# The history stage of a fused attention and MoE kernel: chunks of 512 tokens instead of 256, and a new order of TensorE's work

### Which function is being tuned?

```python
# history attention: features, a scalar weight per token, and the weighted sum over all tokens
eh = _gelu(_ln(historical_data @ hist_W + hist_b, hist_ln_g, hist_ln_b))   # 256 -> 512 features
aw = _gelu(eh @ ctx_W1 + ctx_b1) @ ctx_W2 + ctx_b2                         # 512 -> 128 -> 1
aw = jax.nn.softmax(aw, axis=1)
cc = jnp.sum(eh * aw, axis=1)
...
# fourth block, on the same tokens: keys, which are its values too
kp = (k @ Wq.T + bq).reshape(b, s, H, E)
vp = (v @ Wq.T + bq).reshape(b, s, H, E)
```

### Which lines change?

Chunks are 512 tokens wide (24 of 512 and one of 256). Each of the four projection products of a chunk now fills a bank of its own (0 to 3), and there is only one set of them: product c of chunk n + 1 waits until `normalise(n, c)` has read its bank. `normed`, `hc_raw`, `hc_low`, `k_full`, `k_high` and `k_low` are single buffers; `hc_high` and `eh` stay double. Keys have banks 6 and 7, W1 and W2 share bank 5. The deviation chain of chunk n runs inside iteration n, and all four W1 products, of chunk n - 1, stand ahead of the transposes that spread the deviation of chunk n; behind these stand only the eight transposes of the values. ScalarE alternates the features of chunk n - 1 with the squares of chunk n. In the iterations in which a group of 2048 tokens is exponentiated (`late`), the high part of the next chunk goes ahead of the last square, and the copies of the keys go behind `widen`. The weighted sums are two in an iteration.

```diff
-CH = 256
-NCH = S // CH
-HB = CH // 2
-PW = 2 * CH
-NP = -(-NCH // 2)
-GC = 8
-GP = GC // 2
+CH = 512
+NCH = -(-S // CH)
+GC = 4
 GW = GC * CH
-GROUPS = [(8 * g, 8 * g + 8) for g in range(5)] + [(40, 44), (44, 48), (48, 49)]
+GROUPS = [(4 * g, 4 * g + 4) for g in range(5)] + [(20, 22), (22, 24), (24, 25)]
 NGR = len(GROUPS)
 STEADY = 5
-FRONT_SLOT = 12
+FRONT_SLOT = 6
+SUM_LAG = GC + 3
+KT = CH // P
...
-        hc_raw = sb("hc_raw", [P, 2, KD, CH], scope=la)
+        hc_raw = sb("hc_raw", [P, KD, CH], scope=la)
+        hc_low = sb("hc_low", [P, KD, CH], F32R, scope=la)
         hc_high = sb("hc_high", [P, 2, KD, CH], F32R, scope=la)
-        hc_low = sb("hc_low", [P, 2, KD, CH], F32R, scope=la)
         square = sb("square", [P, CT, CH], scope=la)
...
-        normed = sb("normed", [P, 2, CT, PW], scope=la)
+        normed = sb("normed", [P, CT, CH], scope=la)
...
             def load_chunk(n):
 
-                wait_at(sp, h_low, n - 1)
-                sp.dma_start(hc_raw[:, n % 2], hist_src[:, :, n * CH:(n + 1) * CH]).then_inc(h_loaded[n % 2], 16)
+                wait_at(sp, h_low, KD * n)
+                width = chunk_width(n)
+                sp.dma_start(hc_raw[:, :, 0:width], hist_src[:, :, n * CH:n * CH + width]).then_inc(h_loaded, 16)
...
-            def project(n, half):
-                b = n % 2
-                if half == 0:
-                    pe.wait_ge(h_low, n + 1)
-                wait_at(pe, h_nm, CT * (n - 2) + 2 * half + 2)
-                for c in (2 * half, 2 * half + 1):
+            def project(n):
+                b, width = n % 2, chunk_width(n)
+                for c in range(CT):
                     cols = slice(c * P, (c + 1) * P)
-                    last = product(bank[:, 2 * b + half, (c % 2) * CH:(c % 2 + 1) * CH],
-                                   [(w[:, k, cols], v[:, b, k]) for k in range(KD)
-                                    for w, v in ((w_high, hc_high), (w_low, hc_high), (w_high, hc_low))])
-                last.then_inc(h_proj, 1)
+                    wait_at(pe, h_nm, CT * (n - 1) + c + 1)
+                    if c == 0:
+                        pe.wait_ge(h_high, n + 1)
+                    for k in range(KD):
+                        for w in (w_high, w_low):
+                            nc.tensor.matmul(bank[:, c, 0:width], w[:, k, cols], hc_high[:, b, k, 0:width],
+                                             start=(k == 0 and w is w_high), stop=False)
+                    for k in range(KD):
+                        if c == 0:
+                            pe.wait_ge(h_low, KD * n + k + 1)
+                        last = nc.tensor.matmul(bank[:, c, 0:width], w_high[:, k, cols], hc_low[:, k, 0:width],
+                                                start=False, stop=(k == KD - 1))
+                    last.then_inc(h_proj, 1)
 
             def mean_square(n):
                 pe.wait_ge(h_add1, n + 1)
-                wait_at(pe, h_ve, n)
                 wait_at(pe, h_rw, n)
-                for s in range(2):
-                    last = nc.tensor.transpose(bank[:, 4, CH + s * HB:CH + (s + 1) * HB],
-                                               square1[:, s * HB:(s + 1) * HB], ident)
+                for t in range(chunk_width(n) // P):
+                    last = nc.tensor.transpose(bank[:, 4, t * P:(t + 1) * P], square1[:, t * P:(t + 1) * P], ident)
                 last.then_inc(h_ms, 1)
 
             def spread_rstd(n):
                 pe.wait_ge(h_rs, n + 1)
-                wait_at(pe, h_rw, n)
-                for s in range(2):
-                    last = nc.tensor.transpose(bank[:, 4, s * HB:(s + 1) * HB], h_rstd[:, s:s + 1].broadcast_to([P, P]),
+                for t in range(chunk_width(n) // P):
+                    last = nc.tensor.transpose(bank[:, 4, t * P:(t + 1) * P], h_rstd[:, t:t + 1].broadcast_to([P, P]),
                                                ident)
                 last.then_inc(h_bc, 1)
 
-            def weight_hidden(i, part_of):
-
-                gb, at, width = i // GP % 2, i % GP * PW, pair_width(i)
-                pe.wait_ge(h_eh, CT * i + 2 * part_of + 2)
-                if part_of == 0 and i < NP - 3:
-                    wait_at(pe, h_hid, i)
-                if part_of == 0 and NP - 3 <= i < NP - 1:
-                    pe.wait_ge(h_nm, CT * (NCH - 1))
-                if part_of == 0 and i == NP - 1:
-                    pe.wait_ge(h_hid, NP - 3)
-                for c in (2 * part_of, 2 * part_of + 1):
-                    last = nc.tensor.matmul(bank[:, w1_bank(i), 0:width], w1_hist[:, c, :], eh[:, gb, c, at:at + width],
-                                            start=(c == 0), stop=(c == CT - 1))
-                if part_of == 1:
+            def weight_hidden(n, half):
+
+                if half == 0:
+                    wait_at(pe, h_lg, n)
+                pe.wait_ge(h_eh, CT * n + 2 * half + 2)
+                for c in (2 * half, 2 * half + 1):
+                    last = nc.tensor.matmul(bank[:, 5, 0:chunk_width(n)], w1_hist[:, c, :],
+                                            eh[:, n // GC % 2, c, chunk_cols(n)], start=(c == 0), stop=(c == CT - 1))
+                if half == 1:
                     last.then_inc(h_w1, 1)
 
-            def weight_logit(i):
-                width = pair_width(i)
-                pe.wait_ge(h_hid, i + 1)
-                wait_at(pe, h_lg, i)
-                nc.tensor.matmul(bank[:, 6, 0:width], w2_wide[:, :], hidden[:, 0:width],
+            def weight_logit(n):
+                pe.wait_ge(h_hid, n + 1)
+                nc.tensor.matmul(bank[:, 5, 0:chunk_width(n)], w2_wide[:, :], hidden[:, 0:chunk_width(n)],
                                  start=True, stop=True).then_inc(h_w2, 1)
 
-            def keys_product(n):
-                b = n % 2
-                wait_at(pe, c_vc, n)
-                for m in range(KD):
-                    cols = slice(m * P, (m + 1) * P)
-                    last = product(bank[:, 7, m * CH:(m + 1) * CH],
-                                   [(w[:, k, cols], v[:, b, k]) for k in range(KD)
-                                    for w, v in ((x_high, hc_high), (x_low, hc_high), (x_high, hc_low))])
-                last.then_inc(c_kp, 1)
+            def keys_product(n, m):
+                b, width = n % 2, chunk_width(n)
+                wait_at(pe, c_vc, 2 * (n - 1) + m + 1)
+                cols = slice(m * P, (m + 1) * P)
+                product(bank[:, 6 + m, 0:width],
+                        [(w[:, k, cols], v[:, k, 0:width]) for k in range(KD)
+                         for w, v in ((x_high, hc_high[:, b]), (x_low, hc_high[:, b]), (x_high, hc_low))]
+                        ).then_inc(c_kp, 1)
 
             def values_turn(n):
-                pe.wait_ge(c_kf, n + 1)
-                for t in range(2):
+                pe.wait_ge(c_kf, KD * (n + 1))
+                for t in range(chunk_width(n) // P):
                     for m in range(KD):
-                        last = nc.tensor.transpose(bank[:, 7, t * D + m * P:t * D + (m + 1) * P],
-                                                   k_full[:, n % 2, m, t * P:(t + 1) * P], ident)
-                last.then_inc(c_vt, 1)
+                        last = nc.tensor.transpose(bank[:, 6 + t // 2, t % 2 * D + m * P:t % 2 * D + (m + 1) * P],
+                                                   k_full[:, m, t * P:(t + 1) * P], ident)
+                    if t % 2 == 1:
+                        last.then_inc(c_vt, 1)
 
             dve_s.wait(pe, "x_parts")
             for n in range(NCH):
-                project(n, 0)
+                project(n)
+                if 2 <= n:
+                    weight_logit(n - 2)
+                keys_product(n, 0)
+                mean_square(n)
+                keys_product(n, 1)
                 if 1 <= n:
-                    mean_square(n - 1)
-                    values_turn(n - 1)
-                project(n, 1)
-                if 1 <= n:
-                    spread_rstd(n - 1)
-                if n % 2 == 1 and 0 <= (n - 7) // 2:
-                    weight_logit((n - 7) // 2)
-                if 0 <= (n - 5) // 2:
-                    weight_hidden((n - 5) // 2, (n - 5) % 2)
-                keys_product(n)
-
-            mean_square(NCH - 1)
-            weight_hidden(NP - 3, 0)
-            spread_rstd(NCH - 1)
-            weight_hidden(NP - 3, 1)
-            weight_logit(NP - 4)
-            weight_hidden(NP - 2, 0)
-            weight_hidden(NP - 2, 1)
-            weight_logit(NP - 3)
-            values_turn(NCH - 1)
-            weight_hidden(NP - 1, 0)
-            weight_hidden(NP - 1, 1)
-            weight_logit(NP - 2)
-            weight_logit(NP - 1)
+                    weight_hidden(n - 1, 0)
+                    weight_hidden(n - 1, 1)
+                spread_rstd(n)
+                values_turn(n)
+            weight_logit(NCH - 2)
+            weight_hidden(NCH - 1, 0)
+            weight_hidden(NCH - 1, 1)
```

(264 more changed lines are left out.)

108 lines of the change are left out of this document (42 added, 66 removed).

### What does the profiler show before the change?

One profiled execution on the slowest core, in us unless ns is written; L12 is line 12 of the kernel. 1 busy time (PEld: TensorE's weight loads), 2 busy tenths in 40 slices (PEclk: granted clock), 3 DMA queues, 4 the chain that ended last, 5 costly groups with the idle time before them and its releaser, 6 DMA issues. The chain is left out here.

```text
span 934.3 us, 21231 instructions
## 1 busy us (share of the span) xinstructions
PE 814.9 (87%) x8502; PEld 652.7 (70%) x8502; DVE 647.3 (69%) x1226; ACT 536.3 (57%) x921; POOL 109.6 (12%) x125
## 2 busy tenths in 40 slices
PE   3999999999999999865768769999999999999555
PEld 3888878878878788555536637777777777776354
DVE  3665767878878788882323476898888888876431
ACT  2777787787887877821111004676776776775100
POOL 1323212323222222000001000000000000000010
PEclk9999999999999999967756955999999999999756
DMA  3376545645565456077396172879789778620000
GB/s 105 107 190 176 149 129 151 176 127 151 150 176 149 129 149 162 23 168 270 135 162 178 43 173 62 171 171 211 167 174 207 172 174 196 140 92 2 1 0 6
DMA packets 87062, 127.93 MB, mean 137 GB/s; under 512 B 12010, under 2 KB 76524, under 8 KB 86190
## 3 DMA queue, kind: packets, MB, share of 16 engines
q1 hardware_dynamic: 86964, 126.58, 53.9%
HBM read 86.97 MB, written 39.57 MB: 135 GB/s over the span
## 5 line engine op out<-in xcount | busy, mean ns | idle before, releaser
L1792 DVE TENSOR_REDUCE unit_max<-bank 128x1 f32<-128x512 f32 (+1 forms) x390 | 238.3, 655 | 37.4 <-PE bank L975 34.8
L1328 ACT ACTIVATE prob<-bank 128x1024 f32<-128x1024 f32 (+1 forms) x208 | 192.2, 972 | 86.3 <-PE bank L999 86.1
L667 PE MATMUL bank<-hc_high,w_high 128*128 128x256 f32 x392 | 115.9, 296 | 8.6 <-POOL hc_low L1383 8.4
L999 PEld LDWEIGHTS bank<-q_stack,k_stack 49*128 49x128 f32 x1568 | 106.0, 193 | 16.1 <-ACT q_stack L1320 7.6
L975 PE MATMUL bank<-k_stack,q_stack 49*128 49x512 f32 (+1 forms) x416 | 106.2, 508 | 11.5 <-DVE unit_max L1788 5.7
L667 PE MATMUL bank<-hc_low,w_high 128*128 128x256 f32 x392 | 111.5, 285 | 0.0
L1015 PE MATMUL bank<-prob,vals 128*32 128x128 f32 x3136 | 111.5, 280 | 0.1
L667 PE MATMUL bank<-hc_high,w_low 128*128 128x256 f32 x392 | 111.2, 284 | 0.0
L999 PE MATMUL bank<-q_stack,k_stack 49*128 49x128 f32 x1568 | 106.2, 273 | 4.0 <-ACT q_stack L1320 3.6
L1495 DVE SCALAR_TENSOR_TENSOR normed<-bank,b_centered,rstd_wide 128x256 f32<-128x256 f32 x196 | 85.3, 477 | 25.9 <-ACT rstd_wide L1195 25.9
L1015 PEld LDWEIGHTS bank<-prob,vals 128*32 128x32 f32 x3136 | 82.6, 111 | 23.7 <-issue 20.5
(11 more groups left out here) (307 smaller groups left out, 1262.8 us busy)
## 6 DMA issues: line engine op xcount, KB each, us to landing
k_stack<-k_scratch SPq DMA_DIRECT2D x288, 96.0 KB, 4.6
vals<-v_scratch SPq DMA_DIRECT2D x16, 833.0 KB, 5.5
v_scratch<-vst SPq DMA_DIRECT2D x12, 1088.0 KB, 9.9
hc_raw<-in_ctx_t SPq DMA_DIRECT2D x49, 256.0 KB, 3.1
k_scratch<-k_high SPq DMA_DIRECT2D x49, 256.0 KB, 3.4
k_scratch<-k_low SPq DMA_DIRECT2D x49, 256.0 KB, 3.6
k_stack<-k_scratch SPq DMA_DIRECT2D x96, 104.0 KB, 3.7
w_ffn<-in_l SPq DMA_DIRECT2D x4, 1920.0 KB, 16.2
```

The source lines that it names most:

```text
L667: last = nc.tensor.matmul(out_ap, lhs, rhs, start=(n == 0), stop=(n == len(pairs) - 1))
L999: last = nc.tensor.matmul(bank[:, at + half, t * T:(t + 1) * T], k_stack[s % NKB][half_rows[half], k * P:(k + 1) * P], q_stack[half_rows[h ...
L1328: A(prob[:, e % NPB, :, 0:width], bank[:, at:at + 2, 0:width], ACT.Exp).then_inc(c_exp, 1)
L1792: V.tensor_reduce(unit_max[:, s % 2, u, half:half + 1], bank[:, at[half], 0:width], AX_X, ALU.max, negate=True).then_inc(c_red, 1)
```

### What were the times without the change?

| | |
|---|---|
| median of 3 runs | 946.63 us (936.89, 949.19, 946.63) |
| the profiled execution | 936.06 us, its span 934.3 us |
| history stage, from the profile | about 20 us to about 410 us of the span |
| busy over the span | PE 814.9 us (87%), PEld 652.7 us (70%), DVE 647.3 us (69%), ACT 536.3 us (57%), POOL 109.6 us (12%) |
| busy in 180 to 240 us (a stretch of the history stage) | PE 57.75, PEld 48.02, DVE 48.34, ACT 47.13, POOL 14.55 us; PEclk 1.00 |
| busy in 390 to 400 us (its end) | PE 4.41, DVE 9.90, ACT 9.05 us |

### Faster or slower?

New time over old: 1.0131, so slower.

The changed kernel takes 954.26 us (median of 9 runs, 946.27 to 964.73); the kernel before, timed beside it, 938.1 us (median of 9, 935.94 to 949.19). The ratio is 1.0131, 95% interval 1.0094 to 1.0168: slower by 1.3%, about 12 us. The ratio leaves out one slow execution of the changed kernel, the profiled one (964.73 us), and it is not the quotient of the two medians, which lie 16.2 us apart.

The account below looks back on a forecast made before the run. TensorE was taken to bound the kernel while the history stage runs. Iterations +7 us, exponentials +6, start +2 and end -4 were summed to about +9 us, giving 955 us, range 938 to 976.

Parts of the forecast that it names:

- +7 for the iterations: History stage: 14.9 us per 512 tokens against some 14.6 before without the groups' losses, +0.3 us times 24, +7 us.
- +6 for the exponentials: Iterations with an exponential: some 3.5 us lost against 2.3 before, times five, +6 us.
- +2 for the start: Start of the history stage: a longer start adds 2 us.
- -4 for the end: End of the history stage: fewer leftover weighted sums save 4 us.
- Main cause: Before the next projection: copy and normalise take 1.7 us, eight transposes cover 0.9 us, TensorE idles 0.8 us per iteration.
- the idle time hidden: History stage: the way to faster, TensorE's idle time before the projection being covered, giving 935 us.
- the saving of the wide matmul: TensorE: 36 matmuls of 512 columns take 8.1 us where 72 of 256 take 8.6; own work falls 14.6 to 14.1 us.
- a delay of 1.1: Iterations with an exponential: the high part, 631 ns for half its new width, delays the last square by 1.1 us.
- one of 1.3 us: Iterations with an exponential: the keys' copies behind the widening delay the transposes of the values by 1.3 us.
- The strongest way to clearly slower: ScalarE's alternating features and squares run behind TensorE every iteration; mean-square transposes wait another 0.7 us, giving 973 us.

### Why was the prediction right in its outcome and wrong in its sum?

The prediction said 955 us, 938 to 976, within 2% and rather slower; 954.26 us were measured, 1.3% above the kernel before. The median is nearly hit by chance: the forecast added about 8 us to the 946.63 us of the first three runs, while over nine runs the kernel before has a median of 938.1 us and the change adds about 12. The forecast's own terms (+7 for the iterations, +6 for the exponentials, +2 for the start, -4 for the end) add up to +11, not to the +9 that it gave as their sum. In the traces, up to the vector `cc`, these terms are +16.3, -4.6, +8.7 and -4.7, which is +15.7: two large errors of opposite sign.

**Main cause: right in mechanism and size.** The kernel is slower because an iteration of 512 tokens takes 15.30 us where it took 14.62: a new wait of TensorE in front of the projection costs 0.85 us, and the wide matmuls give back only 0.17. The change leaves one set of projection banks and puts the W1 products ahead of the transposes that spread the deviation. The way from these transposes over a 0.60 us copy on ScalarE and a normalise of about 0.7 us on VectorE to the next projection is then covered only by 0.9 us of transposes. The prediction put the idle time at 0.8 us per chunk of 512; the trace has 0.84 us of idle weight loads at 18 of the 24 hand-overs between chunks, 2.56 us at the first, and at the five with an exponential 2.08 us for the copies of the keys in its place. With two of the four W1 products moved behind the transposes the wait vanished, an iteration fell from 15.30 to 14.45 us, and the kernel took 930.06 us, 0.9903 of the time before (0.9874 to 0.9931) instead of 1.0131; the prediction had named 935 us for the idle time hidden. With the values' transposes moved ahead too, the wait doubled to 1.72 us, the iteration grew to 16.17 us, and that run took 970.91 us. The Trainium skill, in "Perfetto Trace Analysis", section "Optimization Strategy", says that a gap which repeats on the engine that should be saturated can mean too little PSUM for the next tile; the trace agrees that the wait is for a bank, 0.84 us in each plain iteration, but here a new order of the work removed it, with no bank added.

**The step that failed first: the saving of the wide matmul.** The prediction took 0.225 us between starts of 512-column matmuls, an estimate below twice the 0.12 us of 256 columns with no row of 512 columns behind it, and so half a microsecond saved per 512 tokens. The trace has 0.233 us against 0.117 to 0.120 us for 256 columns, at a granted clock of 1.00: almost exactly twice. TensorE's own work fell from 14.62 us (the kernel before, where next to nothing idled) to 14.45 us (the kernel with two W1 products behind, where nothing idles either), by 0.17 us; with the matmuls alone put back to 256 columns an iteration took 0.20 us more. So an iteration grew by 0.68 us, not by 0.3, and 24 of them cost 16.3 us, not 7. The Trainium skill, in "TensorE: Matmul & The Clock Gate", section "Back-to-back issue gap", gives N / 2.4 + 2.5 ns as the gap of an isolated matmul at full clock, 216 ns for 512 columns and 109 ns for 256; by that, 36 matmuls fewer save an estimated 0.09 us. The measured starts are 7 to 10% longer, and on the point that halving the count saves little, the two agree. For a stream of weight loads and matmuls the same section of the Trainium skill gives about 131 ns for 512 columns; the trace does not agree, as such pairs of type fp32r start 233 ns apart here.

**The exponentials: wrong in sign.** The prediction had an exponential cost 3.5 us after against 2.3 before, +6 us in all. Measured were 1.61 us after and 2.92 before, -4.6 us in all. Of the 3.5 us it explained 2.4, a delay of 1.1 and one of 1.3 us; for the rest it gave no reason. Of its two terms the copies of the keys behind the widening were right: the values' transposes waited 1.84 us there, and 1.31 us of it show in the iteration's length, as the wait in front of the projection (0.60 us for the matmul itself) falls away in that iteration. The other, that the high part of the next chunk delays the last square by 1.1 us and so the mean-square transposes, shows with 0.30 us only. A likely reason, not tested alone, is that ScalarE and VectorE had about 0.65 us in hand: in a plain iteration the sum of the squares ends at 209.12 us and its transposes start at 209.77.

**The start: far too small; the end: about right.** The prediction had +2 us for a longer start and -4 us for the end. Measured are +8.7 and -4.7. The first copy of the spread deviation comes 2.6 us later, and the first iterations lose 6.1 us. Before, the W1 product lags several chunks behind the projection, so the first pairs of chunks hold none or less of this work (11.68, 13.56 and 13.75 us instead of 14.62), and the work left over is done at the end, where VectorE's weighted sums bind and TensorE is idle in part. The changed kernel lags by one chunk, and its second iteration already takes 16.49 us, with 2.56 us of waiting for `normalise` in it. That the shorter lag is the reason is read from the two traces and was not tested alone.

**The strongest way to clearly slower did not come.** It was that ScalarE's alternation of features and squares falls behind TensorE in every iteration by 0.7 us, which would have given 973 us. With TensorE's wait taken away by the two W1 products behind the transposes, the same ScalarE order kept up with 14.45 us per chunk, so it had never set the pace at 15.30.

**All four ahead, against none.** Of the four W1 products the place of each matters. With all four ahead, the chain's first half (variance 0.69 us, power 1.12 us) is covered more than it needs and the second half is bare; with all four behind, TensorE waited for the power instead (its weight loads stood still for 1.01 us, the matmul for 0.58), an iteration took 15.24 us, and `cc` was copied 12.3 us earlier, mostly since W1 then covered the late copies of the keys. Two and two cover both halves.

### What carries over to other kernels?

When the only set of PSUM banks is freed at the end of a chain that crosses other engines, find each hand-over of that chain at which the saturated engine goes on waiting, and give each the work that it needs: here 1.7 us of independent matmuls on either side of the spreading transposes were worth 2.3% (0.9903 against 1.0131 of the time before), with no work removed. Read what a wider matmul saves from starts of the same kind of matmul, not from an assumed fixed cost: 512 columns instead of 256 gave 0.17 to 0.20 us of 14.6 here. And look at the lag between stages when a loop is rebuilt: the longer lag before may have been worth something, as work spilled into a tail in which TensorE was idle in part (not tested alone).

### What did the runs show of the hardware?

Two of VectorE's operations on SBUF, a cast and a subtraction, take much longer while GpSimd works on its own subtraction. In the changed kernel the two halves of the keys of one chunk show it, the first ahead of GpSimd's `hc_low` and the second under it:

```profile
195.72 0.42 DVE L1449 CAST k_high<-k_full 128x512 fp32r<-128x512 f32 x1
...
196.17 0.69 DVE L1451 TENSOR_TENSOR k_low<-k_full,k_high 128x512 fp32r<-128x512 f32 x1
...
196.98 2.67 POOL L1355 TENSOR_TENSOR hc_low<-hc_raw,hc_high 128x512 fp32r<-128x512 f32 x2
...
197.23 1.29 DVE L1449 CAST k_high<-k_full 128x512 fp32r<-128x512 f32 x1 [0.36 <-ACT k_full L1190]
...
198.56 1.64 DVE L1451 TENSOR_TENSOR k_low<-k_full,k_high 128x512 fp32r<-128x512 f32 x1
```

The cast goes from 0.42 to 1.29 us and the subtraction from 0.69 to 1.64 us. In an iteration with an exponential GpSimd is done with its subtraction at 182.7 us, and the halves of the keys, from 185.73 us on, take 0.42 and 0.69 us both times. The Trainium skill, in "SBUF — State Buffer", section "Who interferes with whom", says that a VectorE instruction with two SBUF inputs contends with a GpSimd instruction that reads SBUF, and that a cast can take the shared ports too; the trace agrees. In the changed kernel it costs nothing in such an iteration, as VectorE waits 0.81 us for the copy to SBUF anyway. In the kernel with two W1 products behind, that subtraction held `normalise` back from 262.5 to 263.4 us, and the projection's first weight load follows at 264.22 us without a wait, about 0.1 us after the first of the four can have ended (its quarter of 2.72 us): there this contention is likely what stands next.
